# A transformer block on eight cores: layout changes by 32x32 word blocks instead of DMA transposes

### Which function is being tuned?

```python
x = L0_attn_x                                    # (8, 2048, 1024) f32, one item per core
xn = _layernorm(x)
# attention, 16 heads of 64, causal, ALiBi bias
qkv = xn @ w_in + b_in                           # w_in (1024, 3072)
scores = q @ k.T / 8 + slope[h] * (key - query)  # -inf where key > query
attn = softmax(scores) @ v @ w_out + b_out
# feed-forward: activations rounded to 8 bits by row, weights to {-1, 0, 1} * mean|w|
gate = silu(bitlinear(xn, w_gate))               # w_gate, w_up (4096, 1024)
ffn = bitlinear(gate * bitlinear(xn, w_up), w_down)   # w_down (1024, 4096)
return x + attn + ffn
```

### Which lines change?

Every DMA transpose goes. The normalised tile is transposed by TensorE into PSUM and copied out by ScalarE. For the rest, VectorE transposes blocks of 32 by 32 four-byte words (two bf16 numbers or four fp8 codes each) before the store, and four plain loads per matrix, one for each group of 32 partitions, bring in runs of 128 bytes; TensorE then reads its operands with a step of 4 bytes. In attention the products run three steps behind the scores (four buffers of probabilities per head), the heads' sums go round three banks (0, 1, 7), and the projections of all pairs but the first use bank 6 alone. Twelve of the sixteen sums of magnitudes that stood in stage one move to attention, and the weight work there is paced by its megabytes instead of by steps. Weight buffers: 6 instead of 7.

```diff
-NB = 7
+NB = 6
+HBANK = (0, 1, 7)
+def proj_bank(s, qk):
+    return 6 + qk if s == 0 else 6
-LN_ABS = 16
+LN_ABS = 4
@@ attn_order
-                while unit < min(len(units), len(units) * step // (every - 12)):
+                while unit < len(units) and moved + loads[unit] <= sum(loads) * now / (whole - 24.0):
-                if si >= 2:
-                    pv(s, qh, keys[si - 2])
+                if si >= 3:
+                    pv(s, qh, keys[si - 3])
@@ sync
-            e.dma_start(out=self.xnfm.rearrange("p (c t) -> p c t", c=ND)[:, :, 128 * t:128 * t + 128],
-                        in_=self.xb[t % 2].rearrange("t (c p) -> t c p", c=ND),
-                        transpose=True).then_inc(self.d["d_xT%d" % (t % 2)], 16)
         e.wait_ge(self.pe["pe_pv"], self.N_PV)
-        e.dma_start(out=self.mu.rearrange("p (c t) -> p c t", c=4),
-                    in_=self.s_mu.rearrange("t (c p) -> t c p", c=4), transpose=True).then_inc(self.d["d_muT"], 16)
+        e.wait_ge(self.d["d_rbc"], 32 * 16)
+        for q in range(4):
+            self.sp_wT(e, self.mu, self.s_mu, q, "d_muT")
...
-                e.dma_start(out=self.n2T[par].rearrange("p (c t) -> p c t", c=NO),
-                            in_=self.s_n2[128 * s:128 * s + 128, :].rearrange("t (c p) -> t c p", c=NO),
-                            transpose=True).then_inc(self.d["d_n2T%d" % par], 16)
+                n2v = self.s_n2.rearrange("(t b i) (w q k) -> t q i w b k", b=4, i=32, q=4, k=32)
+                for q in range(4):
+                    e.dma_start(out=self.n2T[par].bitcast(I32)[32 * q:32 * q + 32, :].rearrange("i (w b k) -> i w b k", b=4, k=32),
+                                in_=n2v[s, q]).then_inc(self.d["d_n2T%d" % par], 16)
+    def sp_wT(self, e, codes, stored, q, sem):
+        e.dma_start(out=codes.bitcast(I32)[32 * q:32 * q + 32, :].rearrange("i (c g k) -> i c g k", c=2, k=32),
+                    in_=stored.rearrange("(g i) (c q k) -> q i c g k", i=32, q=4, k=32)[q]).then_inc(self.d[sem], 16)
@@ tensor
-        mg = self.mg.bitcast(F8).rearrange("p (c t o) -> p c o t", c=4, o=2)
+        mg = self.mg.bitcast(F8).rearrange("p (c t o) -> p c o t", c=2, o=4)
+    def pe_xT(self, e, t):
+        ...
+        for c in range(ND):
+            ins = e.transpose(bank[:, 128 * c:128 * c + 128], self.xb[t % 2][:, 128 * c:128 * c + 128], self.ident)
@@ pe_proj
-            if g >= 2:
+            if g >= 9:
+                e.wait_ge(self.dve["dve_qk"], g)
+            elif g >= 2:
                 e.wait_ge(self.dve["dve_qk"], g - 1)
@@ dve_quant
-            e.tensor_scalar(out=self.n2b[hf].rearrange("t (c o p) -> t c o p", c=8, o=2),
-                            in0=hs[:, 2048 * hf:2048 * hf + 2048].rearrange("t (c p o) -> t c o p", c=8, o=2),
-                            scalar1=MAGIC, scalar2=None, op0=ALU.subtract).then_inc(self.dve["dve_n2b"], 1)
+            for h in range(2):
+                own.inc(e.tensor_scalar(out=self.nq2.rearrange("t (c h p l) -> t h c p l", c=4, h=2, l=2)[:, h],
+                                        in0=hs[:, 2048 * hf:2048 * hf + 2048].rearrange("t (c p h l) -> t h c p l", c=4, h=2, l=2)[:, h],
+                                        scalar1=MAGIC, scalar2=None, op0=ALU.subtract))
+            e.transpose(out=self.n2b[hf].bitcast(I32), in_=self.nq2.bitcast(I32)).then_inc(self.dve["dve_n2b"], 1)
@@ dve_code
+        own.inc(e.tensor_scalar(out=self.cq.bitcast(F8), in0=chunk, scalar1=self.wsv[w], scalar2=None,
+                                op0=ALU.mult, saturate=False))
-        e.tensor_scalar(out=self.wqm[done % 4].bitcast(F8), in0=chunk, scalar1=self.wsv[w], scalar2=None,
-                        op0=ALU.mult, saturate=False).then_inc(self.dve["dve_code"], 1)
+        e.transpose(out=self.wqm[done % 4].bitcast(I32), in_=self.cq.bitcast(I32)).then_inc(self.dve["dve_code"], 1)
```

More of the change, by code:

```diff
@@ L115, in attn_order @@
     units, unit = attn_units(), 0
+    loads = [sum(MB[kind] for kind, *_ in group) for group in units]
+    moved = 0.0
     keyss = {(s, qh): sorted({k for loc in range(2) for k in PLAN[(head(s, loc), qh)]})
              for s in range(8) for qh in range(2)}
-    every = sum(len(k) for k in keyss.values())
-    step, projs, now = 0, 0, 0.0
+    projs, now = 0, 0.0
     def proj(s):
@@ L143, in spent @@
             if st is not None:
-                us += sum(0.17 + 0.00083 * (q1 - q0) for q0, q1, _ in st["exps"])
-        return us
+                act += sum(0.17 + 0.00083 * (q1 - q0) for q0, q1, _ in st["exps"])
+                pe += 0.06 + 0.00042 * (st["whi"] - st["wlo"])
+        return max(act, pe) + 0.2
+    whole = sum(spent(s, qh, key) for (s, qh), keys in keyss.items() for key in keys)
     for s in range(8):
@@ L156, in attn_order @@
                         order.append(("score", s, qh, loc) + key)
-                step, done = step + 1, done + 1
+                done += 1
                 now += spent(s, qh, key)
@@ L166, in attn_order @@
                     order.extend(units[unit])
+                    moved += loads[unit]
                     unit += 1
-                if si >= 2:
-                    pv(s, qh, keys[si - 2])
-            pv(s, qh, keys[-2])
-            pv(s, qh, keys[-1])
+                if si >= 3:
+                    pv(s, qh, keys[si - 3])
+            for key in keys[-3:]:
+                pv(s, qh, key)
             i = 2 * s + qh
@@ L198, in step_counts @@
             at[ev[1:]] = dict(score=n["score"], exp=n["exp"], mask=n["mask"] if masked else 0,
-                              bank=SBANK[loc][ring[loc] % 2], ring=ring[loc] % 3)
+                              bank=SBANK[loc][ring[loc] % 2], ring=ring[loc] % 4)
             ring[loc] += 1
@@ L275, in __init__ @@
                      self.w_down.rearrange("(t p) (s f) -> s t p f", p=128, s=4)]
[L276 to L278 removed]
+        self.wdst = [w.rearrange("(t p) f -> t p f", p=128) for w in (self.s_mg, self.s_mu, self.s_md)]
         self.memory()
@@ L345, in memory @@
         self.wqk = [b(WK + 2048 * i, 2048) for i in range(2)]
-        self.p_sb = [[b(PB + 1536 * l + 512 * i, 512) for i in range(3)] for l in range(2)]
+        self.p_sb = [[b(PB + 2048 * l + 512 * i, 512) for i in range(4)] for l in range(2)]
         self.o_un = [f(OU + 4096 * l, 2048, 65) for l in range(2)]
@@ L396, in sync @@
         xv = self.x.rearrange("(t p) d -> t p d", p=128)
-        for t in range(4):
+        nv = self.s_n.rearrange("(t p) f -> t p f", p=128)
+        for t in range(2):
+            e.dma_start(out=self.xt[t], in_=xv[t]).then_inc(self.d["d_x%d" % t], 16)
+        e.dma_start(out=self.ident, in_=self.c_id[:]).then_inc(self.d["d_id"], 16)
+        for t in range(2, 4):
             e.dma_start(out=self.xt[t], in_=xv[t]).then_inc(self.d["d_x%d" % t], 16)
@@ L400, in sync @@
         e.dma_start(out=self.m01, in_=self.c_m01[:]).then_inc(self.d["d_const"], 16)
-        for t in range(NT):
-            if 2 <= t < NT - 2:
-                e.wait_ge(self.dve["dve_nb"], t - 1)
+        for t in range(2, NT + 2):
+            e.wait_ge(self.dve["dve_nb"], t - 1)
+            if t < NT - 2:
                 e.dma_start(out=self.xt[(t + 2) % 4], in_=xv[t + 2]).then_inc(self.d["d_x%d" % ((t + 2) % 4)], 16)
-            e.wait_ge(self.gp["gp_xb"], t + 1)
-            e.dma_start(out=self.xnfm.rearrange("p (c t) -> p c t", c=ND)[:, :, 128 * t:128 * t + 128],
-                        in_=self.xb[t % 2].rearrange("t (c p) -> t c p", c=ND),
-                        transpose=True).then_inc(self.d["d_xT%d" % (t % 2)], 16)
[L409 to L413, removed]
+            e.dma_start(out=nv[t - 2], in_=self.nb[t % 2].bitcast(I32)).then_inc(self.d["d_n%d" % (t % 2)], 16)
+            self.sp_loads(e, max(0, min(t - 8, NB)))
+        for q in range(4):
+            self.sp_loads(e, min(N_ATTN, MG_AT + 3 * q))
+            if q == 0:
                 e.wait_ge(self.pe["pe_qk"], 64)
                 self.sp_codes_stored(e, 32)
-            e.dma_start(out=self.mg.rearrange("p (c t) -> p c t", c=4)[:, c:c + 1, :],
-                        in_=self.s_mg[:, 128 * c:128 * c + 128].rearrange("t (c p) -> t c p", c=1),
-                        transpose=True).then_inc(self.d["d_mgT"], 16)
+            elif self.loaded == N_ATTN:
+                self.sp_codes(e, min(64, self.stored + 2))
+            self.sp_wT(e, self.mg, self.s_mg, q, "d_mgT")
         self.sp_loads(e, N_ATTN)
@@ L445, in sync @@
                 self.sp_codes_stored(e, 64 + 8 * (k + 1))
-                e.dma_start(out=self.md.rearrange("p (c t) -> p c t", c=16)[:, 4 * k:4 * k + 4, :],
-                            in_=self.s_md[:, 512 * k:512 * k + 512].rearrange("t (c p) -> t c p", c=4),
-                            transpose=True).then_inc(self.d["d_mdT"], 16)
+                mdv = self.s_md.rearrange("(s g i) (c q k) -> s q i c g k", s=4, i=32, q=4, k=32)
+                for q in range(4):
```

(92 more changed lines are left out.)

88 lines of the change are left out of this document (48 added, 40 removed).

### What does the profiler show before the change?

How to read it: one execution, slowest core, us unless ns; L and a number is a source line. 1 busy time by engine, 2 the same in 40 slices (tenths; PEclk the granted TensorE clock), 3 DMA queues, 4 the chain that set the end, 5 groups by cost and what they waited for, 6 DMA issues and landing times.

```text
span 1356.1 us, 18785 instructions; the slowest of 8 cores (1319.9 to 1356.1 us)
## 1 busy us (share of the span) xinstructions
PE 1171.7 (86%) x5176; PEld 479.1 (35%) x5176; DVE 702.2 (52%) x1231; ACT 515.7 (38%) x941; POOL 124.0 (9%) x187
## 2 busy tenths in 40 slices
PE   1888778669859888395999999999999999999996
PEld 0323323223313222032344444444444444444442
DVE  4775444576756765421145568767758234512121
ACT  2666778659846767240165412211120111000000
POOL 3122020121121011000000000000000000000000
PEclk9989989979978987597999999999999999999998
DMA  9998954969975558979357535754518343387762
GB/s 192 243 225 225 237 129 130 270 178 273 297 199 153 174 168 144 148 125 216 156 147 224 197 105 139 192 173 142 155 62 219 80 109 109 53 212 178 209 183 83
DMA packets 232531, 232.32 MB, mean 171 GB/s; under 512 B 174704, under 2 KB 189424, under 8 KB 232432
## 3 DMA queue, kind: packets, MB, share of 16 engines
q1 hardware_dynamic: 197952, 176.31, 50.4%
q0 software_dynamic: 32176, 46.42, 15.0%
q10 hardware_dynamic: 2304, 8.39, 1.8%
HBM read 151.13 MB, written 50.46 MB: 149 GB/s over the span
## 4 chain that ended last, share of the span: by engine, by line
PE 61%; DMA 14%; DVE 8%; issue 7%; SPq 4%; ACT 4%; POOL 1%; DVEq 0%; ACTq 0%; POOLq 0%
PE pb L567 31%; PE pb L585 15%; PE pb L631 5%; PE pb L663 4%; DMA ar<-s_rec 4%; PE pb L647 3%; DMA ar<-w_gate 3%; DMA s_rec<-ar 3%; PE pb L548 2%; SPq L416 2%; ACT ar L752 2%; DMA ar<-ar 2%; DVE ar L803 1%; DVE ar L967 1%; DVE ar L846 1%
## 5 line engine op out<-in xcount | busy, mean ns | idle before, releaser
L567 PE MATMUL pb<-ar 128*128 128x512 fp8e4 x2048 | 443.2, 379 | 2.8 <-DVE ar L896 1.8
L752 ACT ACTIVATE ar<-pb,ar 128x512 bf16<-128x512 f32 (+3 forms) x522 | 264.4, 604 | 135.6 <-PE pb L647 133.1
L567 PEld LDWEIGHTS pb<-ar 128*128 128x128 bf16 x2048 | 200.1, 98 | 244.2 <-issue 3.5
L585 PE MATMUL pb<-ar 128*128 128x512 fp8e4 x1024 | 222.0, 379 | 3.1 <-DMA ar<-s_n 2.6
L663 PE MATMUL pb<-ar 128*65 128x512 bf16 (+3 forms) x502 | 148.6, 371 | 87.3 <-DVE ar L803 47.9
L727 ACT ACTIVATE ar<-pb,ar 128x512 f32<-128x512 f32 x128 | 88.0, 688 | 352.3 <-PE pb L567 352.3
L896 DVE SCALAR_TENSOR_TENSOR ar<-pb,ar 128x512 f32<-128x512 f32 x128 | 95.6, 749 | 165.9 <-PE pb L567 165.9
L585 PEld LDWEIGHTS pb<-ar 128*128 128x128 bf16 x1024 | 100.0, 98 | 124.6 <-issue 4.5
L631 PE MATMUL pb<-ar 128*128 128x512 bf16 x512 | 142.6, 408 | 0.0
L647 PE MATMUL pb<-ar 64*128 64x512 bf16 (+3 forms) x502 | 112.1, 370 | 14.9 <-ACT ar L752 10.6
L739 ACT ACTIVATE ar<-ar 128x1024 bf16<-128x1024 f32 x96 | 102.8, 1071 | 42.9 <-DMA ar<-w_gate 39.1
(11 more groups left out here) (80 smaller groups left out, 621.3 us busy)
## 6 DMA issues: line engine op xcount, KB each, us to landing
ar<-w_gate SPq DMA_DIRECT2D x64, 512.0 KB, 7.6
ar<-w_up SPq DMA_DIRECT2D x64, 512.0 KB, 5.4
ar<-w_down SPq DMA_DIRECT2D x64, 512.0 KB, 6.8
ar<-x SPq DMA_DIRECT2D x32, 512.0 KB, 6.0
s_n<-ar POOLq DMA_DIRECT2D x32, 512.0 KB, 5.0
ar<-s_rec POOLq DMA_DIRECT2D x32, 256.0 KB, 6.4
s_acc<-ar ACTq DMA_DIRECT2D x16, 512.0 KB, 6.0
ar<-s_acc SPq DMA_DIRECT2D x16, 512.0 KB, 5.9
```

The lines of the kernel that those rows point to most:

```text
L567: ins = e.matmul(self.P[g % 6][:], self.nT[t % 4][:, 128 * c:128 * c + 128], codes[:, c // 2, c % 2, 512 * oc:512 * oc + 512], start=(c == ...
L585: ins = e.matmul(self.P[6 + half][:], self.n2T[s % 2][:, 128 * c:128 * c + 128], md[:, c // 2, c % 2, 512 * half:512 * half + 512], start= ...
L752: ins = e.activation(out=self.p_sb[loc][at["ring"]][:, q0 - 512 * j:q1 - 512 * j], in_=self.P[at["bank"]][0:128, q0 - st["wlo"]:q1 - st["w ...
```

### How long did it take before?

| what | value |
|---|---|
| time, median of 3 runs | 1358.36 us (1353.92 to 1374.68) |
| profiled execution: time, span of the slowest core | 1357.66 us, 1356.1 us |
| spans of the eight cores | 1319.9 to 1356.1 us |
| busy PE / DVE / ACT / POOL | 1171.7 / 702.2 / 515.7 / 124.0 us |
| DMA | 232531 packets, 232.32 MB; 174704 packets under 512 B |

### Did it help?

Run time went up by 1.9%.

The change made the kernel slower: 1384.06 us (median of 4 runs, 1381.99 to 1387.84) against 1360.82 us of the kernel before, ratio 1.0191, 95% interval 1.0139 to 1.0243. The profiled execution took 1381.99 us, its slowest core (core 4) 1380.4 us; the cores span 1361.2 to 1380.4 us, 1372.0 in the mean, against 1336.6 in the mean before.

A forecast was written before the change was run, and what follows sets the result against it. Stages were bounded differently: normalisation by DMA then VectorE, attention by waits for eviction and mask, feed-forward by TensorE. 1358 - 23 - 43 - 14 + 10 + 12 = 1300 us, range 1240 to 1358.

The forecast's parts named there:

- matmuls over codes four bytes apart: Feed-forward: TensorE matmuls reading codes at a 4-byte step were taken at 0.216 us each, as with two bytes.
- 23 us off the normalisation: Normalisation: 10 of its 27.5 MB of transfers go, VectorE becomes the limit, 128 us falls to 105, a gain of 23.
- 43 us off attention: Attention: third bank and third step of lag take half of the 85.3 us of waits, a gain of 43.
- VectorE at 105 us: Normalisation: VectorE becomes the limit with about 1 us more per tile, an estimate, so the stage takes 105 us.
- the other half of the waits: Attention: the single projection bank and extra VectorE passes keep the rest of the 85.3 us of waits.
- extra passes: Attention: extra VectorE passes, together with the single projection bank, keep the half of the 85.3 us of waits not gained.
- The output projection's wait: Output projection: its 14.2 us wait for the last heads' normalisation goes, a gain of 14.
- The up codes: Before the feed-forward: 32768 short runs take 51 us, what 37 us of projection and 14 of gate products leave; 10 us stall.
- Down tiles: Feed-forward: each tile's loads, with residual and output, take 16 us against 13.8 us of products; 12 us lost over the stage.
- The strongest way to the other side: Loads: a 128-byte run costs 40 ns, down tiles last 24 us, up codes come 31 us late: 1431 us; slower given 0.16.

### Why was the prediction wrong?

I forecast 1300 us, a gain of 58; the change cost 23 us, ratio 1.0191.

The main cause of the loss, shown: TensorE reads the fp8 codes, its moving operand, with a step of 4 bytes instead of 2, and each of the 3072 matmuls of the feed-forward then takes 0.225 us instead of 0.216 from start to start, at the same granted clock (0.99 and 1.00 in its two stretches; 1.00 is the upper level, 2.4 GHz). That is 29 us, in the stretch where little but TensorE counts. With the step alone put back to 2 bytes the kernel took 1.0008 of the time before; with the stationary operand alone read from adjacent numbers again it stayed at 1.0164. The step of the prediction that failed here was the sentence that took matmuls over codes four bytes apart at the old 0.216 us, as with two: it carried the rate of one step over to another without a row for it, in the one stage that is bound by that rate.

The page "SBUF — State Buffer" of the Trainium skill, section "Door 1: The DMA port swizzle", says that accesses run at full bandwidth as long as at least two of them fall in the same line of 16 bytes. By that a step of 4 bytes, four codes to a line, would cost nothing. The trace differs, 0.226 against 0.218 us a matmul in two runs that differ in nothing else, and the measurement decides; why the longer step costs 4% was not found out.

Two more steps failed, and in the miss of the forecast they weigh more than the first. I took 23 us off the normalisation because its transfers shrink, and 43 us off attention because half of the 85.3 us of waits of the products with v would go; measured in means over the cores, they gave 0.5 us and cost 3.2, so 69 us of forecast gain did not come. Both steps took what one row stops waiting for as time won; what TensorE would wait for next was allowed for by a guess (VectorE at 105 us, the other half of the waits) and not worked out along TensorE's own chain.

One part of these 69 us is shown. VectorE's block transposes are 94 us of new work (96 at 445 ns, 32 at 1245 ns, 16 at 712 ns). Left out alone, together with the second rounding pass that they need and with the loads as they are, attention shrank from 442.9 to 426.6 us, the normalisation from 136.2 to 132.2, the feed-forward by 8.5, and the kernel took 1.0021 of the time before. So they account for 20 us of the 69 and, with the feed-forward, for 29 us of the whole, as much as the step of the codes. I had booked "extra passes" as keeping back a share of the waits without pricing them; VectorE is idle over a third of attention, but masks, evictions and projections queue behind its passes in order, and TensorE waits for each.

Where the other 49 us went is not shown by a run. With both costs out, attention is 12.6 us and the normalisation 4.8 us shorter than before the change, and TensorE still waits 36.0 us in attention for VectorE to empty the one bank of the projections. A kernel with two banks for the projections and without the transposes was not tried. Nor were the sums of magnitudes tried that the change moved from the normalisation into attention; there ScalarE is busy 321.0 us instead of 310.2.

Point by point:

- Normalisation, 23 us forecast, 0.5 measured (136.7 to 136.2 us). Its DMA share fell from 0.99 to 0.71, as expected, VectorE was busy 95 us, near what I had priced (82, and 1 more for each of 16 tiles), and on the slowest cores VectorE starts the last tile's statistics at 107.5 us instead of 115.2. But I named VectorE as the next limit and forgot the chain behind it: TensorE now also transposes, and a tile goes from ScalarE over GpSimd to TensorE and back. From 104 us to 136 us TensorE worked through the products of the last tiles with hardly a gap. These are its rows (start, length, engine, line, matmuls, and in brackets the idle time before):

```profile
103.53 0.61 PE L635 MATMUL pb<-ar 128*128 128x128 bf16 x8 [3.23 <-POOL ar L1079]
...
113.31 0.61 PE L635 MATMUL pb<-ar 128*128 128x128 bf16 x8
...
118.63 0.61 PE L635 MATMUL pb<-ar 128*128 128x128 bf16 x8 [0.51 <-POOL ar L1079]
...
131.96 3.63 PE L681 MATMUL pb<-ar 128*128 128x512 bf16 x16
136.59 0.56 PE L697 MATMUL pb<-ar 64*128 64x256 bf16 x4 [1.01 <-DVE ar L1060]
```

- In these rows of the normalisation, the transposes of the last two tiles (the lines of 8 short matmuls at 113.31 and 118.63 us) come 10 and 15 us after that of the tile before them, behind products and projections, and everything after 118.63 us is TensorE's own work. That this order alone holds the stage was read from the trace and not tried.
- Attention, 43 us forecast, 3.2 us longer measured. The mechanism was half right: the products' waits for mask and eviction fell from 85.3 to 24.7 us on the slowest cores. But the single projection bank brought 35.4 us of new waits, and with two banks for each purpose the output projection started only 4.7 us earlier than in the changed kernel, while the products waited 51.7 us again. TensorE is idle 102 us of the stage where it was idle 106. I had allowed the bank and the passes together half of the waits; all of them came back in another place.
- The output projection's wait, 14.2 us forecast, 9.6 us measured in the mean of the cores: right. The wait is gone; before, it lasted 14.2 us on the slowest core and up to 21.9 us on others, and some had none. The stage now lasts 69.9 us.
- The up codes, 10 us of stall forecast, none seen: TensorE has no wait for them. The forecast's own working gave 51 us of loads for 51 us of room (37 and 14), so the 10 us did not follow from it.
- Down tiles, 12 us of stall forecast: right in kind, smaller in size. The waits for hidden rows are 9.6 us over the feed-forward, where they were 2.6, and a packet costs 19.5 ns on average where I had taken 25 for a small one.
- The strongest way to the other side was put as dear 128-byte runs, 40 ns each, for 1431 us. They were not dear: with the codes read at 2 bytes, the transposes left out and the same loads, the kernel took 0.9797 of the time before, and its feed-forward is still 7 us longer, which bounds what the short runs cost there. That kernel is no version to use, since the order of the codes needs the transposes.

The terms as measured, in means over the cores, with the forecast behind each: normalisation -0.5 (-23), attention +3.2 (-43), output projection -9.6 (-14), feed-forward +42.2 (+22, all of it waits for loads), sum +35.4 us (-58), which is what the mean span moved (1336.6 to 1372.0). The slowest core moved by 24.3 us only (1356.1 to 1380.4), since the cores had entered the feed-forward between 640 and 674 us before and do so between 640 and 658 us now.

### What carries over to other kernels?

A rate in the profile belongs to the access pattern that it was measured with: when a change alters the step at which the bounding engine reads, put the new step on the list of suspects, however small it looks, and multiply it by the count of instructions. When work moves from the DMA queues to an engine that is "only two thirds busy", give it a price wherever other engines wait for that engine in order; here 94 us of transposes made 29 us of time. And when a bank is taken from one use and given to another, count the wait that the first use had been spared.

### What did the runs show of the hardware?

- A matmul of 512 columns of fp8 follows the one before it after 0.216 us at a step of 2 bytes and after 0.225 us at a step of 4 bytes, at the same granted clock (1.00); reading the bf16 stationary operand with a step of 4 bytes instead of adjacent numbers cost nothing visible (0.227 us of busy time a matmul with adjacent numbers, 0.226 with the step, the codes at 4 bytes in both).
- VectorE transposes blocks of 4-byte words in 445, 712 and 1245 ns for 256, 512 and 1024 words a partition; from these three, some 1.04 ns a word and a fixed part of about 180 ns, an estimate.
- Loads in runs of 128 bytes took 19.5 ns a packet in the mean, larger packets included, with the 16 engines at a share of 0.70; for about the same bytes, double the packets raised that share by a sixth only (59.7% to 69.6%).
